# Gate/up low parts last in VectorE's unit, two scale gathers around the last query power, packed down words at an address of their own

## What was changed

`ffn_lo` of gate/up pieces 0 to 5 stood behind `scores_max` and ahead of `norm_queries` in `dve_slot`; it now stands behind the low part of the next key/value piece. The gathers of pieces 6 and 7 stood at the end of GpSimd's slot 7; piece 6 is now issued at the head of that slot and piece 7 between the last query power and `norm_probabilities`. `packed_dn` moves to an address behind `packed`, its load no longer waits for the nibbles, and `hT0` moves to the address that `packed_dn` had.

```diff
-        packed_dn = at(119776, "packed_dn", [P, 3, D], U16)
+        packed_dn = at(125280, "packed_dn", [P, 3, D], U16)
...
-        hT = [... for c, offset in enumerate((125920, 173664, 73728))]
+        hT = [... for c, offset in enumerate((119776, 173664, 73728))]
...
         def sp_late(sp):
-            sp.wait_ge(s_nib, GU_PIECES)
             for a in range(3):
                 sp.dma_start(packed_dn[0:DOWN_ROWS[a], a, :], dn_q_in[a]).then_inc(s_packed_dn, 16)
...
-        FFN_GATHER_AT = {0: (0,), ... 5: (5,), UNITS - 1: (6, 7), UNITS: (8, 9), UNITS + 1: (10,)}
+        FFN_GATHER_AT = {0: (0,), ... 5: (5,), UNITS: (8, 9), UNITS + 1: (10,)}
...
         def dve_slot(dve, j):
             ...
             if j <= UNITS:
                 scores_max(dve, j - 1)
-            if j < UNITS + 1:
-                for i in FFN_LO_AT.get(j, ()):
-                    ffn_lo(dve, i)
             if j < UNITS:
                 norm_queries(dve, j)
             ...
             if j + 1 < UNITS:
                 piece_lo(dve, "kv", j + 1)
+            if j <= UNITS:
+                for i in FFN_LO_AT.get(j, ()):
+                    ffn_lo(dve, i)
             if j <= EARLY_GU + 1:
                 ffn_nibbles(dve, j - 1)
...
         def pool_slot(pool, j):
+            if j == UNITS - 1:
+                ffn_gather(pool, EARLY_GU)
             if j < UNITS:
                 pool.wait_ge(s_qsq, 4 * (j + 1))
                 ...
                 pool.tensor_tensor(rms[:, 0:4], msq[:, 0:4], half_neg[:, 0:4], ALU.pow).then_inc(s_rq, 1)
             if j == UNITS - 1:
+                ffn_gather(pool, EARLY_GU + 1)
                 norm_probabilities(pool, j - 1)
             if j < UNITS:
                 pool_key_power(pool, j)
```

More of the change, by code:

```diff
@@ L176, in build_program @@
         gact = at(83328, "gact", [P, F])
-        hT = [at(offset, f"hT{c}", [P, 2, 4, P], F32R) for c, offset in enumerate((125920, 173664, 73728))]
+        hT = [at(offset, f"hT{c}", [P, 2, 4, P], F32R) for c, offset in enumerate((119776, 173664, 73728))]
         wq1 = at(71168, "wq1", [P, D])
@@ L1019, in build_program @@
         FFN_LO_AT = {i + 3: (i,) for i in range(EARLY_GU)}
-        FFN_GATHER_AT = {0: (0,), 1: (1,), 2: (2,), 3: (3,), 4: (4,), 5: (5,), UNITS - 1: (6, 7), UNITS: (8, 9), UNITS + 1: (10,)}
+        FFN_GATHER_AT = {0: (0,), 1: (1,), 2: (2,), 3: (3,), 4: (4,), 5: (5,), UNITS: (8, 9), UNITS + 1: (10,)}
         def dve_first(dve):
```

## What the kernel has to compute

```python
x = x + xattn(layernorm(x), ctx, Wq, Wk, Wv, Wo, q_norm_w, k_norm_w)   # 32 heads, 8 key/value heads, RMS norm on q and k
x = x + ffn(layernorm(x), gate, up, down)                              # silu(x Wg) * (x Wu) @ Wd, 4-bit weights
x = x + channel_attention(ctx, layernorm(x), ctx)
x = x + lora_ffn(layernorm(x), W_org, lora_down, lora_up, keys, Wq)    # softmax-routed, 8 experts

def rms_norm(x, w):
    return x * rsqrt(mean(x * x) + EPS) * w

def dequant(qweight, scales, qzeros, g_idx):       # W[k,n] = scales[g[k],n] * (w4[k,n] - (z4[g[k],n] + 1))
    ...
    return (w - z[g_idx]) * scales[g_idx]
```

## Baseline

| | |
|---|---|
| time before, median of 3 | 207.44 us (206.72 to 208.78) |
| the profiled execution, its own time | 207.51 us |
| its span, slowest core (core 1) | 206.0 us |
| spans of the 8 cores | 197.6 to 206.0 us |
| busy: PE, PEld, DVE, ACT, POOL | 177.4, 138.0, 131.9, 102.8, 88.0 us |
| chain that ended last | PE 48%, POOL 14%, issue 12%, DVE 8%, ACT 7%, DMA 4%, another core or an unknown queue 3% |

### Its profile

How to read it: one execution, slowest core, us unless ns; L and a number is a source line. 1 busy time by engine, 2 the same in 40 slices (tenths; PEclk the granted TensorE clock), 3 DMA queues, 4 the chain that set the end, 5 groups by cost and what they waited for, 6 DMA issues and landing times.

```text
span 206.0 us, 3485 instructions; the slowest of 8 cores (197.6 to 206.0 us)
## 1 busy us (share of the span) xinstructions
PE 177.4 (86%) x969; PEld 138.0 (67%) x969; DVE 131.9 (64%) x199; ACT 102.8 (50%) x274; POOL 88.0 (43%) x99
## 2 busy tenths in 40 slices
PE   6549979999898998989989289879999939998894
PEld 6338769659487694876945046768788827776672
DVE  1274846689877878778547335689998625744230
ACT  0474857777868676684663032145365615540111
POOL 1101773653526646262467501850019944593000
PEclk9957999999999999999999859999999975999999
DMA  4899997469999796797709831750019100000001
GB/s 108 283 306 314 339 300 271 154 216 278 262 320 268 229 360 201 252 321 207 235 9 292 286 124 25 264 203 10 0 48 358 56 2 0 0 5 0 2 0 51
DMA packets 11349, 35.84 MB, mean 174 GB/s; under 512 B 2186, under 2 KB 3164, under 8 KB 10946
## 3 DMA queue, kind: packets, MB, share of 16 engines
q1 hardware_dynamic: 9218, 27.16, 40.8%
q0 software_dynamic: 2112, 8.46, 13.6%
HBM read 35.22 MB, written 0.39 MB: 173 GB/s over the span
## 4 chain that ended last, share of the span: by engine, by line
PE 48%; POOL 14%; issue 12%; DVE 8%; ACT 7%; DMA 4%; another core or an unknown queue 3%; POOLq 1%; DVEq 0%; SPq 0%; ACTq 0%
PE bank L546 11%; PE bank L482 11%; POOL lora_w_lo L367 6%; POOL rms L1372 5%; DMA ring<-wq 4%; PE bank L495 3%; PE bank L457 2%; PE bank L705 2%; PE bank L537 2%; ACT qn L856 2%; PE bank L739 2%; PE bank L612 2%; PE bank L727 2%; DVE qn L1100 2%
## 5 line engine op out<-in xcount | busy, mean ns | idle before, releaser
L546 PE MATMUL bank<-ring,aoT 128*128 128x512 f32 x64 | 30.3, 613 | 0.4 <-ACT aoT L839 0.4
L482 PE MATMUL bank<-wq,kvT 128*128 128x512 f32 x96 | 26.0, 424 | 4.3 <-DVE kvT L1032 4.3
L495 PE MATMUL bank<-wkv,kvT 128*128 128x256 f32 x192 | 25.3, 288 | 0.4 <-DVE wkv L272 0.4
L482 PEld LDWEIGHTS bank<-wq,kvT 128*128 128x128 f32 x96 | 19.0, 205 | 9.1 <-issue 5.1
L495 PEld LDWEIGHTS bank<-wkv,kvT 128*128 128x128 f32 x192 | 23.9, 191 | 0.9 <-issue 0.6
L272 DVE TENSOR_TENSOR wq<-ring,wq 128x1024 fp32r<-128x1024 f32 x16 | 19.5, 1218 | 6.9 <-ACT wq L268 6.9
L457 PE MATMUL bank<-ident 128*128 128x128 f32 x122 | 19.2, 318 | 1.9 <-POOL idx_raw L1340 1.9
L457 PEld LDWEIGHTS bank<-ident 128*128 128x128 f32 x122 | 17.6, 227 | 4.5 <-issue 4.5
L546 PEld LDWEIGHTS bank<-ring,aoT 128*128 128x128 f32 x64 | 12.0, 199 | 12.1 <-issue 11.7
L268 ACT ACTIVATE wq<-ring 128x1024 fp32r<-128x1024 f32 x16 | 16.9, 1065 | 3.9 <-DMA ring<-wq 3.9
L367 POOL TENSOR_TENSOR lora_w_lo<-lora_raw,lora_w_hi 128x512 fp32r<-128x512 f32 x12 | 17.4, 1482 | 2.3 <-ACT lora_w_hi L359 2.3
(11 more groups left out here) (167 smaller groups left out, 355.8 us busy)
## 6 DMA issues: line engine op xcount, KB each, us to landing
ring<-wq SPq DMA_DIRECT2D x16, 512.0 KB, 7.7
ring<-wo SPq DMA_DIRECT2D x16, 512.0 KB, 6.4
ring<-wkv SPq DMA_DIRECT2D x8, 512.0 KB, 8.2
lora_raw<-ldown SPq DMA_DIRECT2D x1, 1024.0 KB
lora_raw<-worgT SPq DMA_DIRECT2D x1, 1024.0 KB, 7.4
lora_raw<-lup SPq DMA_DIRECT2D x1, 1024.0 KB, 9.4
packed<-gu_q SPq DMA_DIRECT2D x2, 344.0 KB, 9.4
xacc<-x SPq DMA_DIRECT2D x1, 256.0 KB, 3.0
```

What stands on the lines that cost most here:

```text
L482: mm = pe.matmul(query_bank(j)[:, :], kvT[:, l, kt, 1:3, :], wq[:, j % 2, r, kt, :], start=(kt == 0 and n == 0), stop=(kt == KT - 1 and n ...
L495: mm = pe.matmul(b_kv[:, b * 256:(b + 1) * 256], kvT[:, l, kt, 2 * b:2 * b + 2, :], wkv[:, r, kt, :], start=(kt == 0 and n == 0), stop=(kt ...
L546: mm = pe.matmul(b_res[:, :], aoT[j % 2][:, h, :, :], piece_raw(kind, j)[:, (h % 2) * D:(h % 2 + 1) * D], start=False, stop=(j == UNITS - ...
```

## Forecast, written ahead of the run

TensorE was taken to bound the attention units, with brief stops for the turned queries, and ScalarE's stop to delay the tail. 207.4 - 2 (units) - 3 (tail) = 202.4 us, range 199.0 to 206.5.

## Measured

New time over old: 0.9661, so faster.

The kernel takes 200.28 us (median of 4 runs, 199.31 to 201.44); the kernel before, beside it, 207.08 us (median of 4, 206.51 to 208.78). The ratio is 0.9661, with a 95% interval of 0.9580 to 0.9741. The profiled execution took 199.83 us; its slowest core is core 6, with 198.3 us, and the eight spans lie between 194.6 and 198.3 us where they lay between 197.6 and 206.0 us.

What follows compares the result with a forecast made beforehand.

Steps and rivals of the forecast that it cites:

- The power beside the low part: Units 3 to 7: GpSimd's query power no longer held up by VectorE's low part; 3.0 us at most, 2 counted.
- The stop of ScalarE in the tail: Tail of attention: ScalarE's 6.09 us stop is its instructions queued behind gather bytes; two gathers issued sooner save 3 us.
- The added gathers cost little: GpSimd, last query norm: first gather fits into the wait for the squares, second pushes the probability norm some 0.2 us.
- The strongest way to the other side: ScalarE's stop stays, powers stay slow, gathers hold GpSimd 2.6 us before last norms: 210.0 us; slower by over 1% 0.07.
- The packed words: Packed down words at their new address and their load: off the path, no gain counted.

## Looking back

### Why the prediction was right in its direction and wrong about the tail

The main cause of the measured 0.9661 is the new place of the gate/up low parts, those of the units that still have a query norm. With these five moved and nothing else changed the kernel took 199.09 us in one execution, against 206.2 to 207.9 us of the kernel before on the same chip; with only the last one moved 206.69 and 207.67 us. With the whole change but for the early gathers the ratio was 0.9634 (0.9559 to 0.9709); with only the packed words moved 1.0002 (0.9918 to 1.0086); with only the gathers moved 0.9885 (0.9666 to 1.0104).

**The power beside the low part: right, with the sizes off.** The prediction said that VectorE's low part holds GpSimd's query power up, and counted five slow powers at 2.15 us, three free ones at 0.7 us, and 2 us of gain. There are four slow ones, 2.15 to 2.18 us, and a free one takes 1.04 us; with the low parts moved all eight take 1.04. From the power of unit 3 to that of unit 7 the kernel before takes 50.7 us at best, with only the low parts moved 48.1, which is 2.6 us; the change takes 49.2, since its early gather gives 1.1 back. Unit 3 is the one that was miscounted, and it shows what decides. The kernel before, units 3 and 6 on core 1, each with GpSimd's power and VectorE's low part:

```profile
50.04 1.04 POOL L1372 TENSOR_TENSOR rms<-msq,half_neg 128x4 f32<-128x4 f32 x1 [0.21 <-POOL msq L1369]
...
88.06 2.18 POOL L1372 TENSOR_TENSOR rms<-msq,half_neg 128x4 f32<-128x4 f32 x1 [0.21 <-POOL msq L1369]
...
50.30 1.58 DVE L346 TENSOR_TENSOR gu_early<-gu_raw,gu_early 128x1376 fp32r<-128x1376 f32 x1
...
87.75 1.58 DVE L346 TENSOR_TENSOR gu_early<-gu_raw,gu_early 128x1376 fp32r<-128x1376 f32 x1
```

In unit 3 the power starts first (50.04 against 50.30) and takes 1.04 us although the two overlap; in unit 6 the low part starts first (87.75 against 88.06), and the power ends at 90.24, 0.91 us after the low part has ended. It isn't overlap that costs GpSimd, but to be second. The Trainium skill, page "SBUF — State Buffer", section "SBUF: two separate sides", says that VectorE, in an operation with two inputs in SBUF, and GpSimd, in one that reads SBUF, share a pair of ports under an exclusive lock: who starts first keeps it for the whole instruction, and the other is blocked. The trace agrees on GpSimd, with 1.04 us for the power that came first and 2.15 to 2.18 for the four that came second. It doesn't on VectorE: the low part took 1.58 us in both units, though in unit 3 it started 0.78 us before the power ended.

**The stop of ScalarE in the tail: the step that failed.** The prediction took the 6.09 us for which ScalarE stands ahead of its last copy of the probabilities for ScalarE's own instructions queued behind the gathers' bytes, and expected 3 us from issuing two of the gathers sooner. It was TensorE's signal that came late: on core 1 of before the turned probabilities were done at 113.73, ScalarE went on with them at 118.41, and on core 0 it was VectorE, not ScalarE, that stood for TensorE in this way. The same stop was there with only the packed words moved (6.25 us) and with only the last low part moved (6.24). Nor did the early gathers end it. With only the low parts moved, and the gathers where they were, the idle time was 1.5 us on all eight cores; with only the gathers moved two cores still had 3.3 and 3.4 us. Over the profiled executions 10 of 24 cores had a tail, from the last query power to the layer norm behind attention, of more than 20.6 us in the three kernels that keep the old order of the first five low parts and of the gathers (before, packed words alone, last low part alone), and none of 24 in the three that move the first five low parts and no gather. In two profiled executions of the whole change one core of 16 still had 2.75 us. The gathers, or the VectorE work that follows them, have a part in it all the same: with the gathers held until attention was done, in the old order of low parts, the idle time was 1.7 us on all eight cores. The Trainium skill, page "Perfetto Trace Analysis", section "Tensor Engine Instruction (MATMUL, LD_WEIGHTS)", says that a matmul's end in a profile is worked out from its size, while its semaphore update leaves when PSUM has acknowledged the writes; the 4.7 us from the recorded end to ScalarE's start on core 1 agree with such a gap, but no run shows which part of it was long.

What this second effect is worth shows in the slowest core against the median one. On the chip on which the whole change was measured a second time (200.98 us), the slowest core of an execution took 205.23 us on average before and 199.05 after, the median core 199.04 and 196.09. Of 6.2 us on the slowest core 2.95 are on the median core too; 3.2 are that the slowest core no longer lies 6.2 us above the median but 3.0. Not all of a long tail was the wait: on core 1 of before the late update made 4.5 us of 6.0, and the rest lay behind it, where the granted clock was 0.50 for 6.8 us and four value matmuls took 2.05 us instead of 1.10.

Why updates of TensorE in the tail no longer come late with the low parts moved isn't settled. The moved parts shift by about a microsecond where the gathers and the last norms stand in the tail (the first gather starts 5.0 us after the last power instead of 5.6), and the low part of the last unit with a norm leaves the place ahead of it; no run takes these apart.

**The added gathers cost little: wrong.** The prediction let the first of the two early gathers fit into GpSimd's wait for the squares of the last query norm. It doesn't: it waits for the last query product itself, so it starts when the squares have begun, takes 1.80 us beside VectorE's 1.58 us multiply (core 7 of that second measurement), and the mean of the squares starts 1.1 us later. From power to power the last unit takes 13.0 us with the gathers and 11.9 without; the change without its early gathers took 199.57 us against 200.98 with them, with 194.97 and 196.40 us for the mean core. The runs of the two overlap (198.14 to 200.21 against 198.99 to 201.46). The strongest way to the other side, 210.0 us by 2.6 us of GpSimd held in front of the last norms, had this mechanism; 1.1 us of it came.

**The packed words: right.** The prediction put them off the path; with only them moved the ratio was 1.0002 (0.9918 to 1.0086).

**The sum.** 2 us for the units were 1.3 on the median core: 2.6, less the gather's 1.1 and waits for output weight pieces on some cores (2.4 us on core 6). 3 us for the tail were 3.2 of the slowest core beyond the median one, and came of the other part of the change: that this term was near its size is luck. The time, 200.28 us, lay 2.1 us below the 202.4 that was given.

### What to carry to other kernels

Where GpSimd holds a small link of a chain, don't let a long two-input operation of VectorE start just ahead of it: see in the two timelines who starts first, and move the VectorE work behind the point where the small result is used. Before a wait at the end of a stage is put down to a queue, compare on every core when the awaited work is recorded as done and when the waiter goes on; that the stop was on three of eight cores, one time at another engine, was in the trace of before. And a part of a change that came along is worth a run without it: here the change without the early gathers had the lower median, 199.57 against 200.98 us, though the runs overlap.

### What the hardware showed that was not expected

- TensorE's update can arrive 1.2 to 4.5 us later than on the other cores of the same execution, while indirect gathers run. It made the tail of such a core 0.6 us (core 7 of after) to 6.0 us (core 1 of before) longer. What holds it up stays open.
- Behind a wait of TensorE of 4.7 us (core 1 of before) the granted clock was at its lower level for 6.8 us; the tail was 6.0 us longer, of which the late update made 4.5.
- Late updates aren't bound to attention, and the moved low parts don't end them everywhere: with only the low parts moved, on core 5, matmuls in the FFN were recorded as done at 126.06 (125.24 + 0.82), and ScalarE, free since 127.33, stood for their signal until 127.68, with a gather issued at 125.46.
- To be second costs GpSimd more than the rest of VectorE's instruction: the `msq` of 0.19 us took 1.37 behind a low part of 1.58, and ended 0.06 us after it; the power of 1.04 us ended 0.91 us after it.
- The issue of an indirect gather is held in the same way: 1.80 us beside a multiply of VectorE on core 7 when the change was measured a second time, 1.07 us on core 6 of after, where that multiply had ended before it.
- Keeping the last low part in its old place gives a shorter tail: 19.4 us on the median core against 19.8 with all low parts moved.
